# Five x slots ahead of the w1 pieces, later w1 sums, an eighth gate slot and clips two units behind

**Profiler page.** How to read it: one execution, slowest core, us unless ns; L and a number is a source line. 1 busy time by engine, 2 the same in 40 slices (tenths; PEclk the granted TensorE clock), 3 DMA queues, 4 the chain that set the end, 5 groups by cost and what they waited for, 6 DMA issues and landing times.

```text
span 2169.9 us, 26329 instructions; the slowest of 8 cores (2144.9 to 2169.9 us)
## 1 busy us (share of the span) xinstructions
PE 2036.8 (94%) x9270; PEld 946.2 (44%) x9270; DVE 951.0 (44%) x1262; ACT 879.6 (41%) x873; POOL 259.6 (12%) x251
## 2 busy tenths in 40 slices
PE   3666799999999999999999999999999999999997
PEld 2444344444444444444444444444444444444443
DVE  5875222002787887665333434463222322222222
ACT  3666667565222225656553535452112212212210
POOL 0000000100235344343000000000000000000000
PEclk7777899999999999999999999999999999999999
DMA  9887897998999998989985968899556745755730
GB/s 293 253 276 243 276 324 232 299 322 284 302 280 298 267 281 268 302 282 300 312 292 183 286 208 285 293 311 261 139 129 160 182 129 152 177 143 147 173 103 25
DMA packets 207647, 513.76 MB, mean 237 GB/s; under 512 B 106780, under 2 KB 106780, under 8 KB 170524
## 3 DMA queue, kind: packets, MB, share of 16 engines
q1 hardware_dynamic: 142348, 360.26, 55.3%
q10 hardware_dynamic: 48384, 88.10, 11.7%
q0 software_dynamic: 16784, 63.71, 10.2%
HBM read 400.34 MB, written 88.60 MB: 225 GB/s over the span
## 4 chain that ended last, share of the span: by engine, by line
PE 70%; DMA 15%; ACT 4%; issue 4%; DVE 2%; POOL 2%; DVEq 1%; SPq 1%; ACTq 1%; POOLq 0%
PE ps L671 36%; PE ps L717 28%; DMA at<-bc_scr 6%; PE ps L707 3%; DMA stg<-w1B 3%; DMA a_scr<-sh 2%; PE ps L612 2%; POOL yb L555 2%; DMA stg<-w3B 1%; ACT i L997 1%; DMA h_scr<-sh 1%; DVEq L867 1%; DMA at<-x 1%; ACT stg L990 1%; PE ps L638 1%
## 5 line engine op out<-in xcount | busy, mean ns | idle before, releaser
L671 PE MATMUL ps<-wq,qx 128*128 128x512 fp8e4 x5632 | 1228.0, 381 | 20.1 <-DVE wq L825 9.2
L671 PEld LDWEIGHTS ps<-wq,qx 128*128 128x128 bf16 x5632 | 551.4, 98 | 698.1 <-issue 44.3
L997 ACT ACTIVATE i<-stg,th 128x2048 int16<-128x2048 f32 x132 | 261.3, 1997 | 268.5 <-DVE hmx L868 233.8
L990 ACT ACTIVATE stg<-stg 128x2048 f32<-128x2048 f32 x124 | 236.9, 1925 | 96.1 <-DVE hmx L868 55.4
L1118 ACT ACTIVATE sh<-ps,hsd 128x512 f32<-128x512 f32 x64 | 44.0, 687 | 532.3 <-PE ps L717 532.3
L825 DVE TENSOR_SCALAR wq<-i 128x2048 fp8e4<-128x2048 int16 x88 | 116.8, 1327 | 290.8 <-ACT i L997 280.6
L951 DVE TENSOR_TENSOR sh<-sh 128x512 f32<-128x512 f32 x64 | 44.3, 692 | 423.5 <-ACT sh L1118 423.4
L717 PE MATMUL ps<-qx,at 128*128 128x512 fp8e4 x960 | 212.4, 379 | 0.0
L717 PE MATMUL ps<-qx,wq 128*128 128x512 fp8e4 x960 | 212.4, 379 | 0.0
L866 DVE TENSOR_TENSOR sh<-ps,sh 128x512 f32<-128x512 f32 x151 | 103.5, 685 | 132.7 <-PE ps L671 98.2
L1049 ACT ACTIVATE sh<-ps,sx 128x512 f32<-128x512 f32 x151 | 102.1, 676 | 109.8 <-PE ps L671 69.4
(11 more groups left out here) (113 smaller groups left out, 1244.4 us busy)
## 6 DMA issues: line engine op xcount, KB each, us to landing
stg<-w2T SPq DMA_DIRECT2D x88, 1024.0 KB, 7.9
stg<-w1B SPq DMA_DIRECT2D x84, 1024.0 KB, 10.2
stg<-w3B SPq DMA_DIRECT2D x84, 1024.0 KB, 9.7
stg<-h_scr SPq DMA_DIRECT2D x64, 704.0 KB, 6.2
h_scr<-sh ACTq DMA_DIRECT2D x151, 256.0 KB, 6.5
at<-bc_scr POOLq DMA_DIRECT2D x64, 384.0 KB, 10.0
a_scr<-sh ACTq DMA_DIRECT2D x69, 256.0 KB, 14.8
sh<-a_scr ACTq DMA_DIRECT2D x69, 256.0 KB, 8.5
```

The lines of the kernel that those rows point to most:

```text
L671: ins = pe.matmul(bank(u)[:], qx[:, t * C + c * 128:t * C + (c + 1) * 128], wq_s((m, hb))[:, c * HB:(c + 1) * HB], start=(c == 0), stop=(c ...
L990: sc.activation(stg_s(p), stg_s(p), AF.Abs, accum_out=mcol(p)).then_inc(s_pc, 1)
L997: sc.activation(i16_s(n), stg_s(p), AF.Copy, scale=wscale(PIECES[p][1])).then_inc(s_pc, 1)
```

**Old kernel.**

| | before |
|---|---|
| time, median of 2 runs | 2167.79 us (2167.59 to 2167.98) |
| profiled execution: time, span | 2171.45 us, 2169.9 us |
| busy share of PE, DVE (VectorE), ACT (ScalarE), POOL | 94%, 44%, 41%, 12% |
| PE busy in 0 to 250 us, by 50 us | 12.27, 32.49, 33.09, 33.49, 32.43 us |
| PE busy in 250 to 400 us | 150.00 us of 150 |
| GB/s in 0 to 250 us, by 50 us | 302, 243, 266, 255, 245 |
| GB/s in 250 to 300 us | 324 |
| first matmul of the units | at 243.91 us |
| PE busy in 1700 to 2170 us | 457.85 us of 470 |

**Reference program.**

```
xn = layernorm(x)                                   # (8, 2048, 2048); layernorm without weights
# branch s, on xn (which it normalises once more):
u = silu(conv3(layernorm(xn, w, b) @ in_proj_W.T))  # to 96 channels, depthwise conv along the sequence
s = selective_scan(u, ...) @ out_proj_W.T + xn      # 16 states
# branch g, the quantised feed-forward of xn:
act_quant(x):    per row, round(x * 127 / max|x|), and back
weight_quant(w): per tensor, clip(round(w / mean|w|), -1, 1) * mean|w|
h = silu(act_quant(xn) @ weight_quant(w1).T) * (act_quant(xn) @ weight_quant(w3).T)   # 2048 -> 5632
g = silu(act_quant(h) @ weight_quant(w2).T)                                           # 5632 -> 2048
out = x + s * g
```

**Modification.**

- All of the first five x tiles are loaded ahead of anything else (there were two, then w1 pieces, with two more x tiles between the pieces); there are five x slots, and the later tiles follow from GpSimd as slots come free.
- The 40 w1 sums outside block 0 are spread otherwise: 36 over tiles 0 to 15 and 4 behind them before, 31 over tiles 1 to 15 and 9 behind them after. The four sums of block 0 (`D1`), two on ScalarE and two on VectorE before, are all on VectorE.
- The per-row work of a tile has two operations of VectorE fewer: two reciprocals become one, the 1/127 scaling is done once for all tiles, and one product is folded into the rounding.
- There are eight gate slots instead of seven; the room comes from constants and small buffers that now lie in `i16`.
- Clips of quantised pieces and the w2 spills come two units behind the unit of their piece instead of one. The stores of h go out one unit later, behind ScalarE's piece work, as do the loads of gates.

```diff
-        first_x(0)
-        first_x(1)
+        for t in range(NX):            # NX = 5
+            first_x(t)
...
         for t in range(NT + 1):
             for p in PRO[t]:
                 load_piece(p)
-            if t < 2:
-                first_x(2 + t)
...
-    for _ in range(((_t + 1) * 36) // NT - (_t * 36) // NT if _t < NT else 4):
+    for _ in range((_t * 31) // 15 - ((_t - 1) * 31) // 15 if 1 <= _t < NT else 9 * (_t // NT)):
         _put(PRO[_t], _m1.pop(0))
...
-        for t in range(4, NT):
-            g.wait_ge(s_zt, 4 * (t - 4) + 4)
-            g.wait_ge(s_qi, t - 4 + 1)
+        for t in range(NX, NT):
+            g.wait_ge(s_zt, 4 * (t - NX) + 4)
+            g.wait_ge(s_qi, t - NX + 1)
...
-        for p in D1[:2]:
+        for p in D1:
             dual_sum(p)
+        v.tensor_single_scalar(sxi[:], axc, 1.0 / 127.0, ALU.mult)
...
-        for p in D1[2:]:
-            sc.wait_ge(s_stg[p % NSTG], 16 * (p // NSTG + 1))
-            sc.drain()
-            sc.activation(dump, stg_s(p), AF.Abs, accum_out=mcol(p)).then_inc(s_ds, 1)
...
-            v.reciprocal(r1c[:, c1], std1[:, c1])
-            v.reciprocal(r12c[:, c1], std12[:, c1])
+            v.reciprocal(rcp[:, 2 * t:2 * t + 2], stds[:, 2 * t:2 * t + 2])
...
-            v.tensor_scalar(szc[:, c1], szc[:, c1], tc1[:, c1], 127.0, ALU.mult, ALU.mult)
...
-            v.tensor_single_scalar(qb(t), xt(t), szc[:, c1], ALU.mult).then_inc(s_qi, 1)
+            v.tensor_scalar(qb(t), xt(t), rax[:, c1], tc127[:, c1], ALU.mult, ALU.mult
+                            ).then_inc(s_qi, 1)
...
-NG = 7
+NG = 8
...
-            if u >= 1:
-                for p in AFTER[u - 1]:
+            if u >= 2:
+                for p in AFTER[u - 2]:
                     if PIECES[p][0] == "q":
                         clip_piece(p)
...
+            if U2B - 4 <= u < U3 - 4:
+                load_gate(u - (U2B - 4))
+            if kind == "b" and BORD[UNITS[u]] >= 1:
+                store_h(BORD[UNITS[u]] - 1)
```

More of the change, by code:

```diff
@@ L29 @@
 WN = float(H * C)
+NX = 5
 NSTG = 4
@@ L47 @@
 BORD = {u: i for i, u in enumerate([x for x in UNITS if x[0] == "b"])}
+UB = [x for x in UNITS if x[0] == "b"]
 NEARLY = EARLY * NT
@@ L92 @@
 for _t in range(NT + 1):
-    for _ in range(((_t + 1) * 36) // NT - (_t * 36) // NT if _t < NT else 4):
+    for _ in range((_t * 31) // 15 - ((_t - 1) * 31) // 15 if 1 <= _t < NT else 9 * (_t // NT)):
         _put(PRO[_t], _m1.pop(0))
+assert not _m1
 D1 = []
@@ L107 @@
         _put(AFTER[_u], _m3.pop(0))
-U_SUM3 = 75
+U_SUM3 = 76
 U_FIN3 = 77
@@ L247, in build_core_program @@
     at = SB("at", (128, 46 * 256))
-    ident = SB("ident", (128, 128))
-    identb = SB("identb", (128, 128), BF16)
+    sh2 = SB("sh2", (128, HB))
     onesm = SB("onesm", (128, 128))
@@ L254, in build_core_program @@
     sm = SB("sm", (128, 16))
-    lnw_sb = SB("lnw_sb", (128, NCC))
-    lnb_sb = SB("lnb_sb", (128, NCC))
     mtmp = SB("mtmp", (128, 3 * NK2))
@@ L259, in build_core_program @@
     mv = SB("mv", (128, 2 * NT))
[L260 to L267, removed]
+    rcp = SB("rcp", (128, 2 * NT))
     sxi = SB("sxi", (128, NT))
@@ L294, in mcol @@
         return mtmp[:, i:i + 1]
-    xt = lambda t: at[:, (t % 4) * 2048:(t % 4 + 1) * 2048]
+    r1c = lambda t: rcp[:, 2 * t:2 * t + 1]
+    r12c = lambda t: rcp[:, 2 * t + 1:2 * t + 2]
+    pro = i16[:].bitcast(F32)
+    ident = pro[:, 0:128]
+    identb = i16[:, 256:384].bitcast(BF16)
+    lnw_sb = pro[:, 192:192 + NCC]
+    lnb_sb = pro[:, 208:208 + NCC]
+    bst = pro[:, 224:272]
+    stds = pro[:, 272:304]
+    axc = pro[:, 304:320]
+    tc127 = pro[:, 320:336]
+    rax = pro[:, 336:352]
+    tc1 = pro[:, 352:368]
+    xt = lambda t: at[:, (0, 2048, 4096, 6144, 9728)[t % NX]:][:, 0:2048]
     inproj_sb = at[:, 8192:8192 + NCC * D]
@@ L303, in build_core_program @@
     qbb = lambda t: sh[:, (t % 3) * 1024:(t % 3 + 1) * 1024].bitcast(BF16)
-    dump = i16[:, 0:2048].bitcast(BF16)
     stg_s = lambda p: stg[:, (p % NSTG) * 2048:(p % NSTG + 1) * 2048]
@@ L310, in build_core_program @@
     gs = lambda g: (sh[:, (g % NG) * HB:(g % NG + 1) * HB] if g % NG < 6
-                    else at[:, 44 * KB:46 * KB])
+                    else (at[:, 44 * KB:46 * KB], sh2[:])[g % NG - 6])
     delta = at[0:D, 0:8 * KB]
@@ L345, in build_core_program @@
     s_cst = SEM("s_cst")
-    s_xf = [SEM(f"s_xf{i}") for i in range(4)]
-    s_x = [SEM(f"s_x{i}") for i in range(4)]
+    s_xf = [SEM(f"s_xf{i}") for i in range(NX)]
+    s_x = [SEM(f"s_x{i}") for i in range(NX)]
     s_stg = [SEM(f"s_stg{i}") for i in range(NSTG)]
@@ L365, in build_core_program @@
     s_mtot = SEM("s_mtot")
-    s_ds = SEM("s_ds")
     s_thr = SEM("s_thr")
@@ L474, in _ @@
                 load_piece(p)
-            if t < 2:
-                first_x(2 + t)
             if t == 0:
                 sy.dma_start(out=inproj_sb, in_=dr["inprojT"][:]).then_inc(s_cst, 16)
-                for src, dst in (("lnw", lnw_sb[:]), ("lnb", lnb_sb[:]),
+                for src, dst in (("lnw", lnw_sb), ("lnb", lnb_sb),
                                  ("Alog", A_sb[:]), ("Dp", Dp_c),
@@ L527, in _ @@
         g.drain()
-        g.tensor_single_scalar(ident[:], iob, 0.0, ALU.is_equal)
+        g.tensor_single_scalar(ident, iob, 0.0, ALU.is_equal)
         g.drain()
-        g.tensor_copy(identb[:], ident[:])
+        g.tensor_copy(identb, ident)
         g.memset(onesm[:], 1.0)
@@ L533, in _ @@
         g.tensor_copy(th[:, 15:16], sm[:, 8:9]).then_inc(s_gset, 1)
-        for t in range(4, NT):
-            g.wait_ge(s_zt, 4 * (t - 4) + 4)
-            g.wait_ge(s_qi, t - 4 + 1)
+        for t in range(NX, NT):
+            g.wait_ge(s_zt, 4 * (t - NX) + 4)
+            g.wait_ge(s_qi, t - NX + 1)
             g.dma_start(out=xt(t), in_=dr["x"][t * 128:(t + 1) * 128, :]
-                        ).then_inc(s_x[t % 4], 16)
+                        ).then_inc(s_x[t % NX], 16)
         def load_bc(s):
@@ L624, in turn_q @@
                                        qbb(t)[:, (8 * b + c) * 128:(8 * b + c + 1) * 128],
-                                       identb[:])
+                                       identb)
                 ins.then_inc(s_qt, 1)
@@ L638, in _ @@
                     ins = pe.transpose(ps[b][:, c * 128:(c + 1) * 128],
-                                       xt(t)[:, cc * 128:(cc + 1) * 128], ident[:])
+                                       xt(t)[:, cc * 128:(cc + 1) * 128], ident)
                 ins.then_inc(s_zt, 1)
@@ L725, in x_stats @@
             b6 = bst[:, (t % 2) * 24:(t % 2 + 1) * 24]
-            if t < 4:
+            if t < NX:
                 v.wait_ge(s_xf[t], 16)
             else:
-                v.wait_ge(s_x[t % 4], 16 * (t // 4))
+                v.wait_ge(s_x[t % NX], 16 * (t // NX))
             for i in range(4):
@@ L737, in x_head @@
             v.wait_ge(s_sq, t + 1)
-            v.reciprocal(r1c[:, c1], std1[:, c1])
-            v.reciprocal(r12c[:, c1], std12[:, c1])
+            v.reciprocal(rcp[:, 2 * t:2 * t + 2], stds[:, 2 * t:2 * t + 2])
             v.drain()
-            v.tensor_scalar(xt(t), xt(t), mv[:, 2 * t:2 * t + 1], r12c[:, c1],
+            v.tensor_scalar(xt(t), xt(t), mv[:, 2 * t:2 * t + 1], r12c(t),
                             ALU.subtract, ALU.mult).then_inc(s_zn, 1)
-            v.tensor_tensor(tc1[:, c1], std12[:, c1], r1c[:, c1], ALU.mult)
+            v.tensor_tensor(tc1[:, c1], stds[:, 2 * t + 1:2 * t + 2], r1c(t), ALU.mult)
+            v.tensor_scalar(tc127[:, c1], stds[:, 2 * t + 1:2 * t + 2], r1c(t), 127.0,
+                            ALU.mult, ALU.mult)
             v.drain()
@@ L748, in x_head @@
             v.drain()
-            v.reciprocal(szc[:, c1], axc[:, c1])
-            v.tensor_single_scalar(sxi[:, c1], axc[:, c1], 1.0 / 127.0, ALU.mult)
-            v.drain()
-            v.tensor_scalar(szc[:, c1], szc[:, c1], tc1[:, c1], 127.0, ALU.mult, ALU.mult)
+            v.reciprocal(rax[:, c1], axc[:, c1])
             v.drain()
@@ L784, in mean_sum @@
             v.wait_ge(s_pc, MPASS[m])
-            if m == "1":
-                v.wait_ge(s_ds, 2)
             v.tensor_reduce(wcol(m), mtmp[:, WS[m] * NK2:(WS[m] + 1) * NK2], AXX, ALU.add
@@ L943, in _ @@
                     v.wait_ge(s_gs[i], 16 * len(range(i, NEARLY + NT * NHB, NG)))
-            v.tensor_scalar(rr(w), xo(t)[:, cols], mv[:, 2 * t:2 * t + 1], r1c[:, c1],
+            v.tensor_scalar(rr(w), xo(t)[:, cols], mv[:, 2 * t:2 * t + 1], r1c(t),
                             ALU.subtract, ALU.mult)
@@ L964, in x_roots @@
         def x_roots(t):
-            c1 = slice(t, t + 1)
             va = mv[:, 2 * t + 1:2 * t + 2]
             sc.wait_ge(s_st, t + 1)
-            sc.activation(std1[:, c1], va, AF.Sqrt, bias=eps_c)
-            sc.activation(std12[:, c1], va, AF.Sqrt, scale=1.0 + EPS, bias=eps2_c
-                          ).then_inc(s_sq, 1)
+            sc.activation(stds[:, 2 * t:2 * t + 1], va, AF.Sqrt, bias=eps_c)
```

(14 more changed lines are left out.)

**Predicted.** It took TensorE as full outside the opening, which waiting bytes limit to no less than some 200 us. Terms 13 + 8 + 4 - 12 gave 13 us less: 2155 us, between 2136 and 2169; within 2%: 0.93.

**Effect.** The kernel now needs 0.94% more time.

The changed kernel is slower by 0.9%. Against the kernel before, in the same hours, its time is 1.0094 times as long, with a 95% interval of 1.0067 to 1.0122; runs in which the cores of one die showed a lower clock are left out of every ratio. The eight runs that this leaves took 2183.83 to 2203.62 us, with the middle at about 2189 us; the first two of before had taken 2167.59 and 2167.98.

What follows compares the result with a forecast made beforehand.

Steps and rivals of the forecast that it cites:

- Start and middle: Opening stage: five x tiles first save VectorE 13 us; fewer sums per tile and another x slot save ScalarE 8 us.
- End of the opening: Behind the last x tile: nine w1 pieces instead of four, five more megabytes at about 310 GB/s, add about 12 us.
- Units: TensorE's matmul units after the opening: an eighth gate slot and later clips and stores may remove 4 us of waits.
- The forecast's own way to a slower kernel: Transfers limit the opening, pushed pieces cost 20 us or more, later clips and stores starve a block's first unit: 2176 us.

**Why the prediction was wrong.**

**The main cause.** The loss needs two parts of the change at once: the new opening (five x tiles ahead of all w1 pieces, nine w1 sums instead of four behind the last tile) and the clips of quantised pieces two units behind their piece instead of one. With these two, and with seven gate slots and early stores as before, the kernel took 1.0113 times as long as before; with either alone the loss was not clear of noise. Ratios to the kernel before, with 95% intervals:

| | clips one unit behind | clips two units behind |
|---|---|---|
| old opening, rest as before | 1 | 1.0017 (0.9984 to 1.0049) |
| new opening, rest as before | 1.0029 (0.9992 to 1.0066) | 1.0113 (1.0054 to 1.0172) |
| old opening, eight slots and late stores | 1.0027 (0.9977 to 1.0077) | 1.0027 (0.9986 to 1.0068) |
| new opening, eight slots and late stores | 1.0016 (0.9969 to 1.0062) | 1.0094 (1.0067 to 1.0122), the change |

Two more kernels with both parts, one with the stores early and one with only the store lag taken off, took 1.0079 and 1.0061; one with the new opening and the eighth slot alone 1.0042 (0.9997 to 1.0087). All four kernels with both parts are clear of 1, and none of the six with one or neither is. (The new opening includes the merged small operations and the four sums of block 0 on VectorE here, and where the opening was put back in the changed kernel these stayed.)

The intervals alone leave room for two small costs that add up. The means over the eight cores leave less: in the runs that enter the ratios the mean core took 9.8 to 13.3 us more than before with both parts (three kernels measured beside before on the same chip) and 0.5 to 3.8 us more with one (four kernels). That is 12 us against an estimated 5 for the two parts added. The two kernels in whose runs many cores had a lower granted clock at the start of the units, the new opening alone and the one with neither part, are not among these.

**Start and middle: right.** Five x tiles ahead were to save 13 us of waiting and a third of the waits in the middle 8 us, 21 us in all. On the slowest cores the fourth x tile began 13.5 us earlier, and of two waits of 12.6 us for w1 pieces one of 10.7 us was left. The evictions of the last tile began 19.4 us earlier in the mean over the cores (192.7 instead of 212.1 us).

**End of the opening: right in kind, too small.** Nine pieces instead of four behind the last tile were to add 12 us: five megabytes at 310 GB/s, about 17 us, less some overlap. From the last tile's evictions to the first matmul it took 44.3 instead of 27.6 us, so 16.7 us more, as if nothing overlapped, with three waits of 7.6 to 10.3 us for w1 pieces on the chain. All seven kernels with the new opening took 44.0 to 44.8 us there, all four with the old one 27.5 to 28.1. Of the opening's gain 2.7 us were left where 9 were forecast.

**Units: the step that failed.** The eighth slot and later clips and stores were to remove 4 us of waits. From the first matmul to the end the kernel took 11.5 us more in the mean over the cores (1928.1 instead of 1916.6 us). The forecast's own way to a slower kernel, clips so late that a block's first unit starves, is not what happened: on the slowest cores TensorE's waits for quantised weights went from 9.2 to 10.7 us only. The time went in two places:

- *The change into the last stage, 5.2 us, from the 128th product of gate and w3 output to the end.* This is shown. A clip frees one of two int16 buffers, and ScalarE's scaling of the piece two places later waits for it (4.04 to 4.37 us for each pair of w2 pieces). A pair took 8.5 to 8.8 us instead of 6.9, the last w2 clips and the pieces of h behind them came later, and on the slowest core TensorE waited 5.45 us for the transposed h and then ran at half the clock for some 5 us. In all six kernels with late clips the stretch from the 128th product to the end took 1012.0 to 1013.4 us, in the five others 1006.8 to 1007.9. The forecast asked which of TensorE's waits a later clip would end, and not who else waits for a clip.
- *The w3 blocks and the three blocks behind them, 6.3 us, and the distance between the cores.* In the w3 blocks VectorE multiplies stored gates, loaded back from DRAM, with the w3 output. From 530 to 830 us, in the mean over the cores, it waited 8 us for gates and 33 us for ScalarE's scaling in the kernel before, 11 and 38 us with the new opening alone, 32 and 6 us with late clips alone, and 48 and 7 us with both. That waiting goes with the loss but is not shown to be its cause: with late stores, eight slots, the new opening and clips one unit behind it was 39 us for gates, and the loss was not clear of noise. The w3 blocks took 292.0 to 302.6 us in the four kernels that had both parts, against 279.4 to 289.9 in the five others profiled on chips at full clock. With the old opening and late clips alone they took 285.9 us, less than the 289.9 of before, which pays for the 5 us at the end. Of the change's own 6.3 us only 2.1 lie in the w3 blocks and 4.0 in the three blocks behind them. These took 325.7 us before and 327.2 to 329.8 us in all seven kernels with eight slots, whatever their opening and clips (with seven slots 323.6 to 325.9, but 329.2 with both parts), so that share may be the eighth slot's.

So where 13 us less were forecast, the mean core took 8.7 us more and the slowest core 17.1 us more. That the time stayed within 2%, as forecast, is no merit of the mechanism: all its terms are small against 2170 us.

**The slowest core.** The sum was made for one core, but the time is that of the slowest, and the cores no longer lose alike. In the profiled execution of the changed kernel the pairs drift apart. Windows from 530 to 830 us of core 0, then of core 4 (busy PE, PEld, DVE, ACT, POOL with counts, granted clock, DMA share, GB/s):

```profile
530.00:830.00 300.00, 284.89 (x1276) 126.11 (x1275) 200.22 (x221) 68.89 (x44) 104.48 (x69) 0.97 0.93 264
```

```profile
530.00:830.00 300.00, 300.00 (x1392) 136.00 (x1391) 231.22 (x244) 88.08 (x61) 121.53 (x80) 1.00 0.96 297
```

Cores 0, 1, 6 and 7 move 264 to 280 GB/s there and wait, cores 2 to 5 move 292 to 299 GB/s and hardly wait; before, all eight moved 279 to 289. Both kinds have their transfer engines 93 to 97% busy. The Trainium skill, page "Trainium Architecture — The Big Picture", section "The hierarchy (trn2)", says that two cores share one HBM stack, core 0 with core 1 and so on. The trace agrees so far as the cores of a pair lose or keep their rate together.

A stall costs more than its wait. Core 0 of the changed kernel, TensorE's timeline, then the window behind the stall:

```profile
769.54 5.93 PE L677 MATMUL ps<-wq,qx 128*128 128x512 fp8e4 x16 [4.49 <-DVE sh L870]
```

```profile
769.50:775.50 6.00, 5.93 (x16) 2.04 (x16) 1.81 (x2) 0.00 (x0) 2.21 (x1) 0.60 0.98 194
```

After 4.49 us without work the granted clock is 0.60 in the mean, most of it at 1.2 GHz, and the unit's 16 matmuls take 5.93 us; at a clock of 1.00 a unit takes about 3.45 us (core 4: 1392 matmuls in 300 us, 16 to a unit).

**What stays open.** Why the opening decides what late clips do 300 us later is not settled. One trace of it is that the old opening lets the two cores of a pair start their units 5 us apart in the mean (3.3 to 7 us over the twelve pairs of three kernels with it profiled at full clock), the new one 2.5 us. Over the 24 pairs of the six kernels with late clips the closer a pair starts, the longer its w3 blocks (correlation -0.59); over the 20 pairs with early clips there is nothing (-0.06). Part of the -0.59 is the difference between the two openings: over the 16 pairs that have late clips and the new opening it is -0.43. That fits cores of a pair that collide when nothing else paces them, but the distance was never set by itself, and the profiles are one for each kernel.

**What to carry to other kernels.**

Before an operation is moved later, list everything that waits for it, on all engines: a clip off TensorE's path held ScalarE's next scaling through a double buffer and cost 5 us at the end. Where cores can fall behind one another, forecast the slowest core and not the mean: 2 us in the mean of a stage was 16 us on its slowest core. When two parts of a change each cost nothing clear alone, only the runs with one, the other, both and none show that they cost together.

**What the runs showed of the hardware that was not expected.**

- With all eight cores busy with transfers, pairs of cores can go apart for 300 us, 264 to 280 GB/s beside 292 to 299, with the same program and the same work. Which pair falls behind changes from run to run.
- On one of the chips the granted clock was 0.81 in the first 100 us of the units, with TensorE busy throughout and 364 matmuls instead of 440; some pairs of cores had it and others did not, and the w1 blocks took 20 us more.
- An eighth gate slot made the gates land later on some cores: with new opening, early stores and early clips in 8.5 to 12.3 us, by core, beside 8.5 to 9.5 us with seven. What that did to the w3 blocks is not shown: they took 289.5 us with eight slots and 295.0 with seven, on chips with different clocks.
